# Loading the expert weights and the key row once, behind the first router's stores

**Trace summary.** The page is one execution under the profiler, slowest core; times in us unless marked ns, Lnnn a source line. Parts: engine busy times, 40 slices in busy tenths (PEclk is TensorE's granted clock), DMA queues, the critical chain, the costliest instruction groups (busy, mean ns, idle before and its releaser), DMA issues. The chain is left out here.

```text
span 1821.3 us, 38274 instructions
## 1 busy us (share of the span) xinstructions
PE 1627.3 (89%) x12578; PEld 1259.8 (69%) x12578; DVE 1178.6 (65%) x2306; ACT 896.2 (49%) x1939; POOL 654.5 (36%) x389
## 2 busy tenths in 40 slices
PE   4799999999999999999999999995587988558799
PEld 2577777777777777777777777774455766445577
DVE  5466766576666766676667666675485685548467
ACT  2566666666666666666666666662131202213110
POOL 1633453344433443345334443442227002032700
PEclk7899999999999999999999999998588998858799
DMA  2000000000000000000000000001702000070201
GB/s 76 9 33 16 16 16 32 16 16 16 32 16 16 16 19 29 16 16 16 32 16 16 16 32 16 16 16 25 171 20 53 1 2 8 7 186 23 53 1 47
DMA packets 62794, 53.44 MB, mean 29 GB/s; under 512 B 12320, under 2 KB 57376, under 8 KB 62240
## 3 DMA queue, kind: packets, MB, share of 16 engines
q1 hardware_dynamic: 60448, 48.18, 9.3%
q0 software_dynamic: 2304, 4.72, 1.1%
HBM read 27.72 MB, written 8.39 MB: 20 GB/s over the span
## 5 line engine op out<-in xcount | busy, mean ns | idle before, releaser
L663 DVE TENSOR_REDUCE negmax<-S 128x1 f32<-128x640 f32 (+7 forms) x512 | 385.9, 754 | 260.0 <-PE S L422 254.9
L576 ACT ACTIVATE probs<-S,negmax 128x640 f32<-128x640 f32 (+7 forms) x512 | 379.4, 741 | 347.1 <-DVE negmax L663 331.7
L439 PEld LDWEIGHTS TP<-ident,probs 128*128 128x128 f32 x2320 | 256.6, 141 | 157.5 <-issue 143.2
L715 POOL TENSOR_TENSOR KL<-KT,KH 64x1024 fp32r<-64x1024 f32 x132 | 323.9, 2454 | 107.7 <-ACT KH L535 92.5
L439 PE MATMUL TP<-ident,probs 128*128 128x128 f32 x2320 | 355.1, 280 | 8.1 <-ACT PT L552 7.6
L419 PE MATMUL S<-KH,Q 128*128 128x512 f32 (+3 forms) x768 | 301.9, 393 | 11.3 <-POOL KL L715 11.3
L452 PE MATMUL O<-PT,V 128*64 128x128 f32 x4668 | 311.6, 278 | 0.0
L640 DVE COPY PT<-TP 128x512 f32<-128x512 f32 (+3 forms) x386 | 203.1, 554 | 151.8 <-PE TP L439 148.2
L708 POOL TENSOR_TENSOR Q<-QT,Q 64x1024 fp32r<-64x1024 f32 x66 | 156.3, 2369 | 359.7 <-ACT Q L535 337.6
L452 PEld LDWEIGHTS O<-PT,V 128*64 128x64 f32 x4668 | 249.5, 136 | 20.5 <-issue 5.6
L419 PE MATMUL S<-KL,Q 128*128 128x512 f32 (+3 forms) x768 | 256.2, 346 | 0.0
(11 more groups left out here) (174 smaller groups left out, 2113.3 us busy)
## 6 DMA issues: line engine op xcount, KB each, us to landing
xb<-XT SPq DMA_DIRECT2D x32, 512.0 KB, 3.3
w_f<-w_in SPq DMA_DIRECT2D x16, 512.0 KB, 8.0
wqk<-wqk_in SPq DMA_DIRECT2D x32, 128.0 KB, 2.1
table<-xn_f SPq DMA_DIRECT2D x8, 512.0 KB, 3.7
wu<-wu_in SPq DMA_DIRECT2D x33, 64.0 KB, 2.8
X<-x_in SPq DMA_DIRECT2D x4, 512.0 KB, 5.9
keyrow_f<-keyrow_in SPq DMA_DIRECT2D x4, 512.0 KB, 6.1
keylow_f<-keyrow_in SPq DMA_DIRECT2D x4, 512.0 KB, 9.7
```

The costliest lines, as they stand in the source:

```text
L439: last = nc.tensor.transpose(TP[n % 2][:, (k - a) * P:(k - a + 1) * P], probs[:, h, pi % 2, k * P:(k + 1) * P], ident[:, :])
L576: nc.scalar.activation(probs[:, h, i % 2, 0:w], S[h][:, 0:w], ACT.Exp, bias=negmax[:, i % 2, h:h + 1], accum_out=rowsum[:, u, i, h:h + 1]) ...
L663: nc.vector.tensor_reduce(out=negmax[:, i % 2, h:h + 1], in_=S[h][:, 0:(i + 1) * P], op=ALU.max, axis=AX.X, negate=True).then_inc(max_read ...
L715: nc.gpsimd.tensor_tensor(KL[rows, par, h, :], KT[OWN[h], :], KH[OWN[h], par, h, :].bitcast(F32), ALU.subtract).then_inc(k_split, 1)
```

**Timings so far.**

| | us |
|---|---|
| median of 3 runs | 1824.22 (1823.96 to 1825.11) |
| profiled execution, time | 1823.07 |
| profiled execution, span | 1821.3 |

**Computes.**

```python
x = x + attn_a(layernorm(x), w_q, w_k, w_v, w_u, b_u)
x = x + ffn(layernorm(x), router_weight, expert_bias, w1, w2, sw1, sw2)
x = x + attn_b(layernorm(x), w_qkv, w_proj, b_proj)
x = x + ffn(layernorm(x), router_weight, expert_bias, w1, w2, sw1, sw2)

def ffn(x, ...):                     # E = 64 experts, K = 6, H = 128, F = 64, CAP = 48
    scores = sigmoid(x @ router_weight.T)
    _, top_idx = top_k(scores + expert_bias, K)
    probs = top_scores / (sum(top_scores) + 1e-20)
    # the first CAP tokens of each expert, in token order
    hmid = gelu(einsum('ech,ehf->ecf', xs, w1))
    y = einsum('ecf,efh->ech', hmid, w2)
    out = zeros.at[token_of].add(y_pair * pair_w)
    shared = gelu(x @ sw1.T) @ sw2.T
    return out + shared
```

**Change tried.** The ten transfers of keylow (2 x 512 KB), w1 and w2 (4 x 512 KB each) leave their place ahead of the table's stores. They are issued behind these stores, in the first expert layer only, into tensors that are allocated for the rest of the kernel. The wait for them stands at the end of the first router block. The second layer has neither the transfers nor the wait. Nothing else is changed.

```diff
--- before.py
+++ after.py
@@ -94,14 +94,17 @@
         attention_a(nc, x, X, XT, mean_var, rstd, shift, ident, ident_in, causal_in, wqk_in, wv_in, wu_in, bu_in)
         if stop == "a":
             return store(nc, X, out, sem)
-        experts(nc, X, XT, mean_var, rstd, shift, ident, rw_in, eb_in, w1_in, w2_in, sw1_in, sw2_in,
+        w1 = sb("w1", [P, HE, P])
+        w2 = sb("w2", [P, HE, P])
+        keylow = sb("keylow", [P, T // 2])
+        experts(nc, X, XT, mean_var, rstd, shift, ident, rw_in, eb_in, w1_in, w2_in, w1, w2, keylow, sw1_in, sw2_in,
                 keyrow_in, table, 0, out)
         if stop == "f":
             return store(nc, X, out, sem)
         attention_b(nc, X, mean_var, rstd, shift, ident, wqB_in, wkvB_in, wpB_in, bpB_in, headmask_in)
         if stop == "b":
             return store(nc, X, out, sem)
-        experts(nc, X, XT, mean_var, rstd, shift, ident, rw_in, eb_in, w1_in, w2_in, sw1_in, sw2_in,
+        experts(nc, X, XT, mean_var, rstd, shift, ident, rw_in, eb_in, w1_in, w2_in, w1, w2, keylow, sw1_in, sw2_in,
                 keyrow_in, table, 1, out)
 
 
@@ -733,26 +736,23 @@
     nc.all_engine_barrier()
 
 
-def experts(nc, X, XT, mean_var, rstd, shift, ident, rw_in, eb_in, w1_in, w2_in, sw1_in, sw2_in,
+def experts(nc, X, XT, mean_var, rstd, shift, ident, rw_in, eb_in, w1_in, w2_in, w1, w2, keylow, sw1_in, sw2_in,
             keyrow_in, table, layer, out):
     tag = f"f{layer}"
     layernorm(nc, X, mean_var, rstd, shift, tag)
     ctx = ExitStack()
     with ctx:
-        w1 = ctx.enter_context(nc.sbuf_tensor(f"w1_{tag}", [P, HE, P], F32))
-        w2 = ctx.enter_context(nc.sbuf_tensor(f"w2_{tag}", [P, HE, P], F32))
-        keylow = ctx.enter_context(nc.sbuf_tensor(f"keylow_{tag}", [P, T // 2], F32))
         gather_idx = ctx.enter_context(nc.sbuf_tensor(f"gather_idx_{tag}", [P, NS], I32))
         slot_key = ctx.enter_context(nc.sbuf_tensor(f"slot_key_{tag}", [P, 2, NS], F32))
         slot_mask = ctx.enter_context(nc.sbuf_tensor(f"slot_mask_{tag}", [P, GS, 2, GE // 2], F32))
         router(nc, X, XT, rstd, shift, ident, rw_in, eb_in, sw1_in, sw2_in, keyrow_in, table,
-               w1_in, w2_in, w1, w2, keylow, gather_idx, slot_key, slot_mask, tag)
+               w1_in, w2_in, w1, w2, keylow, gather_idx, slot_key, slot_mask, layer == 0, tag)
         routed(nc, X, ident, w1, w2, keylow, table, gather_idx, slot_key, slot_mask, mean_var, rstd, shift,
                out if layer else None, tag)
 
 
 def router(nc, X, XT, rstd, shift, ident, rw_in, eb_in, sw1_in, sw2_in, keyrow_in, table,
-           w1_in, w2_in, w1, w2, keylow, gather_idx, slot_key, slot_mask, tag):
+           w1_in, w2_in, w1, w2, keylow, gather_idx, slot_key, slot_mask, load_experts, tag):
 
 
     ctx = ExitStack()
@@ -835,21 +835,22 @@
                 sp.dma_start(keyrow[h * E:(h + 1) * E, :], keyrow_in[:, h * T // 2:(h + 1) * T // 2]).then_inc(rest_loaded, 16)
             sp.dma_start(sw1[:, :], sw1_in).then_inc(rest_loaded, 16)
             sp.dma_start(sw2[:, :, :], sw2_in.rearrange("(k p) c -> p k c", p=P)).then_inc(rest_loaded, 16)
-            for h in range(2):
-                sp.dma_start(keylow[h * E:(h + 1) * E, :], keyrow_in[:, 0:T // 2]).then_inc(w_loaded, 16)
-            for c in range(B):
-                m = slice(c * HE // B, (c + 1) * HE // B)
-                sp.dma_start(w1[:, m, :], w1_in.rearrange("m p f -> p m f")[:, m, :]).then_inc(w_loaded, 16)
-                sp.dma_start(w2[:, m, :], w2_in.rearrange("m p c -> p m c")[:, m, :]).then_inc(w_loaded, 16)
             for g in range(B):
                 sp.wait_ge(normed, (g + 1) * BT)
                 sp.dma_start(tab[:, g * BT:(g + 1) * BT, 0:C], xn[:, g % 2, :, :]).then_inc(xn_stored[g % 2], 16)
                 sp.wait_ge(weights_ready, g + 1)
                 sp.dma_start(tab[:, g * BT:(g + 1) * BT, C:], weights[:, g % 2, :, :]).then_inc(w_stored[g % 2], 16)
+            if load_experts:
+                for h in range(2):
+                    sp.dma_start(keylow[h * E:(h + 1) * E, :], keyrow_in[:, 0:T // 2]).then_inc(w_loaded, 16)
+                for c in range(B):
+                    m = slice(c * HE // B, (c + 1) * HE // B)
+                    sp.dma_start(w1[:, m, :], w1_in.rearrange("m p f -> p m f")[:, m, :]).then_inc(w_loaded, 16)
+                    sp.dma_start(w2[:, m, :], w2_in.rearrange("m p c -> p m c")[:, m, :]).then_inc(w_loaded, 16)
+                sp.wait_ge(w_loaded, 16 * (2 + 2 * B))
             for u in range(2):
                 sp.wait_ge(xn_stored[u], 16 * B // 2)
                 sp.wait_ge(w_stored[u], 16 * B // 2)
-            sp.wait_ge(w_loaded, 16 * (2 + 2 * B))
 
         @block.tensor
         def _(pe):
```

**After the run.** The edit saved 1.6% of the run time.

| | before | after |
|---|---|---|
| median, us | 1824.09 (1822.63 to 1825.11) | 1794.89 (1788.74 to 1798.81) |
| ratio to before | | 0.9837, 95% interval 0.9806 to 0.9869 |
| profiled execution, time and span, us | 1823.07, 1821.3 | 1792.46, 1790.7 |
| PE busy, us | 1627.3 | 1623.1 |
| DVE busy, us | 1178.6 | 1178.3 |

What follows compares the result with a forecast made beforehand. PE, though busiest, was not taken to bound the router stage; the path ran through the xn store, refill and weights product. -15.7 - 16.0 + 0.5 = -31.2 us, so 1824.2 - 31.2 = 1793.0 us, range 1789.5 to 1798.0.

Steps and rivals of the forecast that it cites:

- The main cause: Both routers: GpSimd's xn refill waits for the first store behind ten loads, 22.73 us idle in the second layer.
- Keeping the weights in SBUF for the second layer: Second expert layer: the 5 MB of loads are gone; no separate gain was summed for this.
- The weights product moves up by 15.7 and 16.0 us: Routers: without the late refill, the product starts 15.7 us earlier in the second layer, 16.0 us in the first.
- The step before it: Second router: first xn store goes out near 1595, lands by about 1601; the 3.45 us refill ends near 1605.
- 0.5 us taken off for the batches behind it: Routers: later batches keep their old spacing; VectorE's about 8 us per batch just fits; 0.5 us off in all.
- The late loads stay hidden: First router: 5 MB issued near 1312 land by about 1339, block ends near 1350; hidden by some 11 us.
- The way to a slower kernel: First router: late loads overrun it, landing 31 us behind its new end, giving 1828 us; slower had chance 0.01.
- The range: Whole kernel: 1789.5 to 1798.0 us around the predicted 1793.0 us.
- The chances: Whole kernel: faster 0.97, same 0.02, slower 0.01.

**Why the prediction was right, and which term was too small.**

- **The main cause: the third batch's refill waited for a store that stood behind 5 MB of loads.** GpSimd refills the first xn buffer in each router only when that buffer's store has landed, and the first product of the weights comes behind the refill in its program. Said: moving the loads behind the stores takes this wait off the path in both routers. It held. The wait in the second router fell from 22.73 to 4.44 us and the router from 98.1 to 83.9 us; the first one from 98.6 to 83.8 us. With the new order alone and the second layer's loads kept, the kernel took 1795.3 us, no more than with the whole change (1794.9 us in one set of runs, 1796.9 us in the set of this run, where the kernel before took 1825.8 us). With the loads left in front and two more xn buffers, so that no refill waits for a store, it took 1792.4 us against 1825.8 us. These two show the cause, the second one without moving a transfer. It gained 4.5 us more than the change, as the fourth batch's refill no longer waits for its store either.
- **Keeping the weights in SBUF for the second layer.** Said: gone from the second layer, and worth as much as moving them. It held: with residency alone the kernel took 1811.1 us, 14.7 us less than before, all in the second router (83.8 us); the first stayed at 98.2. Since a load behind the stores is hidden as well, residency adds nothing to the order.
- **The weights product moves up by 15.7 and 16.0 us.** GpSimd's first product of the weights was to start as soon as its input is there. It did: counted from each router's start it moved from 33.6 to 18.0 us in the second router and from 34.0 to 18.1 us in the first, by 15.6 and 15.9. The step before it was off without harm: the store was to land near 10.4 us after the router's start, and GpSimd went on at 11.9 (1586.10) in the second router and at 10.6 in the first, still ahead of the product's input at 18.0.
- **0.5 us taken off for the batches behind it: too small, the one term mis-sized.** The routers gained 14.2 and 14.8 us, 29.0 together, and not 31.2. The prediction let the later batches follow with their old spacing, and gave no row for the 0.5 us. By its own sum the term measures 15.7 + 16.0 - 29.0 = 2.7 us. The fourth batch's refill had taken 3.95 us, most of it while VectorE waited; now it runs beside VectorE's mask, chosen and keys and takes 5.24 us. The first router before, with the fourth refill and the starts of VectorE's third and fourth round:

```profile
1307.54 3.95 POOL L976 TENSOR_SCALAR xn_f<-X,rstd,shift 128x128 f32<-128x128 f32 x8 [4.33 <-DMA table<-xn_f]
...
1311.19 0.83 DVE L1013 TENSOR_TENSOR biased_f<-scores_f,eb_f 128x512 f32<-128x512 f32 x1
...
1320.59 0.69 DVE L1013 TENSOR_TENSOR biased_f<-scores_f,eb_f 128x512 f32<-128x512 f32 x1
```

  and after the change:

```profile
1287.58 0.69 DVE L1028 TENSOR_TENSOR mask_f<-marked_f,biased_f 128x512 bf16<-128x512 f32 x1
1287.72 5.24 POOL L977 TENSOR_SCALAR xn_f<-X,rstd,shift 128x128 f32<-128x128 f32 x8 [4.34 <-DMA table<-xn_f]
1288.31 0.82 DVE L1033 TENSOR_TENSOR chosen_f<-mask_f,scores_f 128x512 f32<-128x512 bf16 x1
...
1290.44 1.22 DVE L1045 TENSOR_TENSOR keys_f<-mt_f,keyrow_f 64x1024 f32<-64x1024 bf16 x1
1291.59 0.70 DVE L1014 TENSOR_TENSOR biased_f<-scores_f,eb_f 128x512 f32<-128x512 f32 x1
...
1292.93 1.04 POOL L988 TENSOR_TENSOR weights_f<-chosen_f,total_f 128x512 f32<-128x512 f32 x1
...
1293.02 1.97 PE L865 MATMUL tp_f<-ident,xn_f 128*128 128x128 f32 x8 [2.61 <-POOL xn_f L977]
...
1299.70 1.06 PE L890 MATMUL mt_f<-ident_bf_f,mask_f 128*64 128x128 bf16 x8
...
1300.81 1.23 DVE L1045 TENSOR_TENSOR keys_f<-mt_f,keyrow_f 64x1024 f32<-64x1024 bf16 x1 [2.94 <-PE mt_f L890]
1302.06 0.69 DVE L1014 TENSOR_TENSOR biased_f<-scores_f,eb_f 128x512 f32<-128x512 f32 x1
```

  The transpose of the fourth batch waits for that refill, the mask's transpose stands behind it, and VectorE's keys<-mt waits for that (2.94 us). VectorE's fourth round thus starts 10.5 us after its third in the first router and 10.9 in the second, where it was 9.4 in both. These 1.1 and 1.5 us of gain lost make nearly all of the 2.7 us.

  Why the refill takes longer is less sure. Of its eight instructions, each 0.45 us with VectorE idle, single ones now took up to 0.95 us; VectorE's `chosen` product, two inputs in SBUF, took 0.82 us in the overlap and 0.69 us otherwise, while `biased`, with two such inputs as well, kept to 0.70 us. The Trainium skill, "SBUF — State Buffer", section "Who interferes with whom", says that a VectorE instruction with two SBUF inputs contends with a GpSimd instruction that reads SBUF. The longer refill and `chosen` agree with it, and it is mostly GpSimd that lost time here; no run took the overlap away at equal timing, so this reading is argued. That the refill, with its wait for the second xn store, sets the spacing is shown: in the kernel with four xn buffers, where no refill waits for a store, the fourth round starts 7.8 us after the third:

```profile
1294.72 0.67 DVE L1010 TENSOR_TENSOR biased_f<-scores_f,eb_f 128x512 f32<-128x512 f32 x1
...
1302.52 0.69 DVE L1010 TENSOR_TENSOR biased_f<-scores_f,eb_f 128x512 f32<-128x512 f32 x1
```

- **The late loads stay hidden.** Said: landed by 1339, some 71 us after the first router's start at 1268, and the block's end at 1350, some 82 us after it. Measured, in a trace where that router starts at 1264.2: traffic over by 1332 (68 us) and the block's end at 1348 (84 us). The margin is some 15 us where 11 were said. The way to a slower kernel needed them 31 us behind that end; by the prediction's own numbers this gives 1793 + 31 = 1824 us, no loss and no gain, and not the 1828 us that it names.
- **The range, and some luck in it.** The term that was too small leaves out 2.2 us, and the measured 1794.9 us lies 1.9 us above the 1793.0 us said. The four times after the change spread over 10 us (1788.7 to 1798.8). In the first trace the routers gave 29.0 us and the untouched stages another 1.6 (-3.9 and +2.3); in a second trace of the same kernel the first attention was 6.0 us longer and the middle 2.4 shorter. In the first attention's opening a pair of matmuls took 1.13 us in the first trace after the change, where the clock was granted in full (2.4 GHz), and 2.07 to 2.08 us in the trace before and in the second one after. The half width of some 4 us was needed for this more than for the routers. Two of the four single times lie outside the range of 1789.5 to 1798.0, one at either end; their median lies in it.
- **The chances.** The 0.97 for a faster kernel holds for a gain clear of noise. Counted only from 2% on, neither the gain that was said (1.7%) nor the measured one (1.6%) would be one, and the prediction does not say which it means.

**What to carry to other kernels.**

A store that frees a buffer can be on the path although nobody needs what it writes yet: in a queue that issues in program order, put it ahead of loads that nobody needs yet, or give the buffer another copy. Price such a move by the wait that ends last in the stage, and then walk the stage once more with the stall gone, since operations that used to run alone now overlap. Bytes saved are worth nothing where the bytes are hidden: with the new order in place, 5 MB fewer changed no time that could be measured (1796.9 us without them, 1795.3 us with them).

**What the hardware showed that was not expected.**

- Most of the store's lateness was not in its transfer. Before the change the first xn store of the second router could have gone at about 1594.7, when TensorE took up the same tiles; SyncE was still issuing loads and issued it at 1614.06. The two of keylow took under 0.6 us each to issue, the first two of w1 and w2 0.70 and 2.24 us, but the third took 6.59 us and the later ones 1.7 to 2.0 us. Three issues of the trace before (start us, us to issue):

```profile
1597.79 6.59 SPq L842 DMA_DIRECT2D w_f<-w_in  x1
...
1612.00 2.01 SPq L843 DMA_DIRECT2D w_f<-w_in  x1
...
1614.06 1.74 SPq L846 DMA_DIRECT2D table<-xn_f  x1
```

  From the store's issue to GpSimd's start it then took 1620.81 - 1614.06 = 6.75 us. The late loads after the change show the same, 0.6 us for the first two of w1 and w2 and then this one:

```profile
1312.42 4.71 SPq L848 DMA_DIRECT2D w<-w_in  x1
```

  In every trace here the third of w1 and w2, issued right behind four or more other transfers of 512 KB, took 4.71 to 7.96 us to issue. So SyncE itself was held up while it issued these loads, and with it every transfer that stands later in its program. What in the queue makes an issue slow was not tested.
- A stretch can be recorded at granted clock 1.00 while its matmuls last as long as at 0.50 (2.07 and 2.08 us for the same pair, which took 1.13 us in another trace at 1.00). Durations of a repeated operation are the safer reading of the clock.
